# One half of the gathers in each of two stages, loaded by the sync queue instead of GpSimd

## What was changed

The first half of iteration 46, b = 0, of stages 0 and 1 is no longer gathered by GpSimd. The sync engine loads its 1024 rows one by one into `Win[0]`, each with its own DMA whose source row comes from a register; eight registers are loaded at a time from a list of source nodes. The consumers of that half read `Win[0]` and wait for the new semaphores; all later waits on `gathered[k][0]` count one half less, and the loops over iterations are split at 46.

```diff
+BY_ROW = 46
+ROW_PARTS = 2
+REGS = 8
...
+        def node_rows_at(eng, kind, c):
+            _, nodes = nc.values_load_multi_w_load_instructions(
+                row_list[0:1, ds(c, REGS)], engines=[kind], min_val=0, max_val=NODES - 1,
+                skip_runtime_bounds_check_because="sources are node numbers")
+            return list(nodes)
...
+            def load_by_row(k, table):
+                for n in range(ROW_PARTS):
+                    sp.dma_start(row_list[:], src_rows[n:n + 1, :]).then_inc(list_in, 16)
+                    sp.wait_ge(list_in, 16 * (k * ROW_PARTS + n + 1))
+                    with sp.Fori(0, BATCH) as j:
+                        for r in range(0, P, REGS):
+                            for p, n0 in enumerate(node_rows_at(sp, SP, j * P + r)):
+                                sp.dma_start(Win[0][r + p:r + p + 1, ds(n * BATCH + j, 1), :],
+                                             table[ds(n0, 1), :]).then_inc(by_row[n], 16)
...
             sp.wait_ge(rows_out, 96)
             for b in range(2):
                 load_rows3(b, b * HALF, srow_in[b])
+            load_by_row(0, x)
             for u in range(UNITS):
                 sp.wait_ge(t_ready[0], u + 1)
                 sp.dma_start(unit_rows(table1, u), unit_of(X, u)).then_inc(t_stored[0], 16)
             for m in range(2, AHEAD + 2):
                 load_ahead(m)
+            sp.wait_ge(t_stored[0], 16 * UNITS)
+            sp.wait_ge(scaled[0], BY_ROW + 1)
+            load_by_row(1, table1)
...
-            def gather_half(k, table, used, i, b):
-                pool.wait_ge(idx_ready[k][b], i + 1)
+            def gather_half(k, table, used, i, b, passed=0):
+                pool.wait_ge(idx_ready[k][b], i + 1 - passed)
                 if used is not None:
-                    pool.wait_ge(used[b], i)
+                    pool.wait_ge(used[b], BY_ROW if passed and type(i) is int else i)
...
+            def gathers_but_one(k, table, used):
+                for b in range(2):
+                    gather_half(k, table, used, 0, b)
+                with pool.Fori(1, BY_ROW) as i:
+                    for b in range(2):
+                        gather_half(k, table, used, i, b)
+                gather_half(k, table, used, BY_ROW, 1)
+                gather_half(k, table, used, BY_ROW + 1, 0, 1)
+                gather_half(k, table, used, BY_ROW + 1, 1)
+                with pool.Fori(BY_ROW + 2, ITERATIONS) as i:
+                    for b in range(2):
+                        gather_half(k, table, used, i, b, 1 - b)
...
-            gathers(0, x, scaled)
+            gathers_but_one(0, x, scaled)
             pool.wait_ge(t_stored[0], 16 * UNITS)
-            gathers(1, table1, summed[1])
+            gathers_but_one(1, table1, summed[1])
...
+                gathered_half(k, BY_ROW - 1, 0, BY_ROW + 1)
+                gathered_half(k, BY_ROW - 1, 1, BY_ROW)
+                if k == 0:
+                    for n in range(ROW_PARTS):
+                        act.wait_ge(by_row[n], 16 * BATCH * P)
+                    weigh_rows(BY_ROW, 0, Win)
+                gathered_half(k, BY_ROW, 1, BY_ROW + 1)
...
-                rows = Gw[b] if k == 0 else G[b]
+                listed = type(i) is int and i == BY_ROW and k == 1 and b == 0
+                rows = Gw[b] if k == 0 else Win[b] if listed else G[b]
...
+                elif listed:
+                    for n in range(ROW_PARTS):
+                        pe.wait_ge(by_row[n], 2 * 16 * BATCH * P)
```

More of the change, by code:

```diff
@@ L47, with gnn_program @@
 ZERO_COLS = WIDE // ZERO_PARTS
-def gnn_program(nc, x, edge_attr_t, first_dst, dst_t, src_t, weight_t, w0_t, w1, w2, e_w1, e_w2, e_w3,
+def gnn_program(nc, x, edge_attr_t, first_dst, dst_t, src_t, src_rows, weight_t, w0_t, w1, w2, e_w1, e_w2, e_w3,
                 e_wd1, e_wd2, w_last, row_vectors, e_b1, e_b2, e_bd1, out):
@@ L84, in gnn_program @@
         first = sb("first", [1, CHUNKS], i32)
+        row_list = sb("row_list", [1, BATCH * P], i32)
         rowI = sb("rowI", [P, CHUNKS], i32)
@@ L213, in gnn_program @@
         gathered = [[sem(f"gathered{k}{b}") for b in range(2)] for k in range(4)]
+        list_in = sem("list_in")
+        by_row = [sem(f"by_row{n}") for n in range(ROW_PARTS)]
         onehot = [[sem(f"onehot{k}{b}") for b in range(2)] for k in range(3)]
@@ L355, in window_starts, with gathered_before @@
             return list(starts)
+        def node_rows_at(eng, kind, c):
[3 more added lines that the diff above has]
+            return list(nodes)
+        def gathered_before(k, i, b):
+            if k > 1 or b == 1 or type(i) is int and i <= BY_ROW:
+                return i * (16 * HALF)
+            return i * (16 * HALF) - 16 * HALF
         class Steps:
@@ L618, in next_indices @@
                 i, b = LOOPED + h // 2, h % 2
-                act.wait_ge(gathered[k][b], (i + 1) * (16 * HALF))
+                act.wait_ge(gathered[k][b], gathered_before(k, i, b) + 16 * HALF)
                 if i + 1 < ITERATIONS:
@@ L623, in next_indices, with weigh_rows @@
                     indices(k + 1, b, 0)
[L625 to L632, removed]
+            def weigh_rows(i, b, rows=G):
                 act.wait_ge(summed[0][b], i)
@@ L635, in weigh_rows @@
                 for j in range(HALF):
-                    last = nc.scalar.activation(Gw[b][:, j, :], G[b][:, j, :], ACT.Copy,
+                    last = nc.scalar.activation(Gw[b][:, j, :], rows[b][:, j, :], ACT.Copy,
                                                 scale=wt[:, ds(i * 2 * HALF + b * HALF + j, 1)])
@@ L643, in _, with gathered_half, indices_ahead, indices_past_one @@
             act.wait_ge(edges_loaded, 48)
[L644 to L648, removed]
-                    weigh_rows(i, b)
+            def gathered_half(k, i, b, following):
+                act.wait_ge(gathered[k][b], gathered_before(k, i, b) + 16 * HALF)
+                act.sem_inc(gate["act"], 1)
+                indices(k, b, following)
+                if k == 0:
+                    weigh_rows(i, b)
+            def indices_ahead(k):
+                with act.Fori(0, LOOPED) as i:
+                    for b in range(2):
+                        gathered_half(k, i, b, i + 1)
+            def indices_past_one(k):
+                with act.Fori(0, BY_ROW - 1) as i:
+                    for b in range(2):
+                        act.wait_ge(gathered[k][b], i * (16 * HALF) + 16 * HALF)
+                        act.sem_inc(gate["act"], 1)
+                        indices(k, b, i + 1)
+                        if k == 0:
+                            weigh_rows(i, b)
+                gathered_half(k, BY_ROW - 1, 0, BY_ROW + 1)
+                gathered_half(k, BY_ROW - 1, 1, BY_ROW)
+                if k == 0:
+                    for n in range(ROW_PARTS):
+                        act.wait_ge(by_row[n], 16 * BATCH * P)
+                    weigh_rows(BY_ROW, 0, Win)
+                gathered_half(k, BY_ROW, 1, BY_ROW + 1)
+                with act.Fori(BY_ROW + 1, LOOPED) as i:
+                    for b in range(2):
+                        gathered_half(k, i, b, i + 1)
+            indices_past_one(0)
             def node_rows(s, u):
@@ L728, in _ @@
             turned_rows_to_acc(0)
-            indices_ahead(1)
+            indices_past_one(1)
             for h in range(LAST_HALVES):
@@ L1444, in source_broadcast, with half_sums @@
                        start=False, stop=True).then_inc(src_bc, 1)
-            def half_sums(k, i, b):
-                rows = Gw[b] if k == 0 else G[b]
+            def half_sums(k, i, b, late=True):
+                listed = type(i) is int and i == BY_ROW and k == 1 and b == 0
+                rows = Gw[b] if k == 0 else Win[b] if listed else G[b]
                 pe.wait_ge(onehot[k][b], i + 1)
@@ L1451, in half_sums @@
                     pe.wait_ge(scaled[b], i + 1)
+                elif listed:
+                    for n in range(ROW_PARTS):
+                        pe.wait_ge(by_row[n], 2 * 16 * BATCH * P)
                 else:
-                    pe.wait_ge(gathered[k][b], i * (16 * HALF) + 16 * HALF)
+                    pe.wait_ge(gathered[k][b], (gathered_before(k, i, b) if late else i * (16 * HALF)) + 16 * HALF)
                 for j in range(HALF):
@@ L1473, in sums, with iteration @@
                 tally_half(k, 0, 0)
-                with pe.Fori(1, LOOPED) as i:
-                    half_sums(k, i, 0)
+                def iteration(i, late):
+                    half_sums(k, i, 0, late)
                     tally_half(k, i - 1, 1)
-                    half_sums(k, i, 1)
+                    half_sums(k, i, 1, late)
                     tally_half(k, i, 0)
+                with pe.Fori(1, BY_ROW) as i:
+                    iteration(i, False)
+                iteration(BY_ROW, False)
+                with pe.Fori(BY_ROW + 1, LOOPED) as i:
+                    iteration(i, True)
                 tally_half(k, LOOPED - 1, 1)
@@ L1786 @@
```

(1 more changed line is left out.)

## The computation

```python
# layer 1
msgs = edge_val[:, None] * x[edge_src]
h = jax.ops.segment_sum(msgs, edge_dst, num_segments=N_NODES)
out = jax.nn.relu(jnp.einsum('nd,od->no', h, W) + b)
...
# layer 2, twice
h = x @ W
msg = h[src] * norm[:, None]
out = jax.ops.segment_sum(msg, dst, num_segments=n_nodes) + b
...
# layers 3 and 4: messages from both ends of an edge through small products, then sums by node
```

## The kernel as it stood

| | |
|---|---|
| time, median of 3 | 6147.31 us (6142.81 to 6153.4) |
| the profiled execution: time, span | 6148.63 us, 6146.4 us |
| GpSimd busy | 4466.4 us (73%) |
| TensorE busy | 3908.9 us (64%) |
| VectorE busy | 2949.5 us (48%) |
| ScalarE busy | 1056.7 us (17%) |
| chain that ended last: DMA, PE, POOL, issue | 32%, 23%, 23%, 14% |
| POOL's gathers (L549) on that chain | 19% |

### Its profile

The page is one execution under the profiler, slowest core; times in us unless marked ns, Lnnn a source line. Parts: engine busy times, 40 slices in busy tenths (PEclk is TensorE's granted clock), DMA queues, the critical chain, the costliest instruction groups (busy, mean ns, idle before and its releaser), DMA issues.

```text
span 6146.4 us, 87419 instructions
## 1 busy us (share of the span) xinstructions
PE 3908.9 (64%) x21062; PEld 3287.5 (53%) x21062; DVE 2949.5 (48%) x6773; ACT 1056.7 (17%) x3224; POOL 4466.4 (73%) x4182
## 2 busy tenths in 40 slices
PE   3434434656656555555567888888876666666664
PEld 3333334656656543333347888888654444445443
DVE  6555556555555555555565555555551111111114
ACT  2222223000000000000012111111352222222222
POOL 7777776777777767777765777777258888888884
PEclk6666556565565665555568999999985555555556
DMA  5222222211111222222224555555245555555554
GB/s 159 53 53 53 53 53 59 53 52 52 52 52 52 63 54 53 53 53 53 53 65 141 149 153 150 150 153 149 59 66 72 73 71 70 73 70 70 72 71 103
DMA packets 553911, 484.98 MB, mean 79 GB/s; under 512 B 101177, under 2 KB 480441, under 8 KB 553858
## 3 DMA queue, kind: packets, MB, share of 16 engines
q0 software_dynamic: 226304, 272.90, 23.3%
q1 hardware_dynamic: 321170, 208.24, 11.8%
q10 hardware_dynamic: 6384, 3.21, 0.2%
HBM read 399.56 MB, written 84.39 MB: 79 GB/s over the span
## 4 chain that ended last, share of the span: by engine, by line
DMA 32%; PE 23%; POOL 23%; issue 14%; DVE 4%; ACT 3%; ACTq 1%; DVEq 1%; POOLq 0%; SPq 0%
POOL space L549 19%; DMA sums<-R,RX 17%; DMA space<-table,IX 8%; PE ps L1455 8%; DMA space<-in_x,IX 4%; POOL sums L588 4%; PE ps L1581 3%; PE ps L1582 3%; PE ps L1591 2%; DMA space<-table_p,IX 2%; PE ps L1600 2%; PE ps L1580 2%; ACT space L636 2%; DVE acc L1015 1%; PE ps L1568 1%
## 5 line engine op out<-in xcount | busy, mean ns | idle before, releaser
L549 POOL DMA_INDIRECT space<-table,IX x1664 | 1584.7, 952 | 576.9 <-issue 514.1
L1455 PE MATMUL ps<-space 128*128 128x128 f32 x4992 | 1139.3, 421 | 1085.3 <-ACT space L636 555.1
L1455 PEld LDWEIGHTS ps<-space 128*128 128x128 f32 x4992 | 1064.8, 324 | 1154.2 <-issue 864.4
L588 POOL DMA_INDIRECT sums<-R,RX x832 | 1292.9, 1554 | 417.5 <-issue 182.3
L1015 DVE TENSOR_TENSOR acc<-acc,ps 128x128 f32 x2496 | 717.0, 287 | 896.8 <-PE ps L1455 638.5
L549 POOL DMA_INDIRECT space<-table_p,IX x832 | 787.2, 946 | 352.6 <-issue 279.3
L549 POOL DMA_INDIRECT space<-in_x,IX x832 | 789.2, 949 | 258.3 <-issue 252.6
L1723 PE MATMUL ps<-Mw,ET 128*128 128x128 f32 x1664 | 420.5, 432 | 464.2 <-ACT Mw L841 464.2
L1351 DVE TENSOR_TENSOR ET<-ps,srcF 128x512 f32<-128x512 f32 x196 | 135.6, 692 | 1115.3 <-PE ps L1723 1112.5
L1723 PEld LDWEIGHTS ps<-Mw,ET 128*128 128x128 f32 x1664 | 362.5, 321 | 524.7 <-ACT Mw L841 391.1
L614 ACT COPY IX<-srcI 128x8 int32 (+1 forms) x418 | 81.3, 195 | 2717.9 <-DMA space<-table,IX 1977.9
(11 more groups left out here) (215 smaller groups left out, 5615.0 us busy)
## 6 DMA issues: line engine op xcount, KB each, us to landing
space<-in_edge_attr_t SPq DMA_DIRECT2D x104, 512.0 KB
space<-table_q SPq DMA_DIRECT2D x832, 64.0 KB
space<-table_x SPq DMA_DIRECT2D x832, 64.0 KB
space<-table,IX POOLq DMA_INDIRECT x1664, 2.5
space<-in_x,IX POOLq DMA_INDIRECT x832
space<-table_p,IX POOLq DMA_INDIRECT x832
sums<-R,RX POOLq DMA_INDIRECT x832
sums<-zeros SPq DMA_DIRECT2D x30, 320.0 KB, 4.6
```

The costliest lines, as they stand in the source:

```text
L549: pool.indirect_dma_start(G[b][:, j, :], None, table, bass.IndirectOffsetOnAxis(ap=IX[b][:, j:j + 1].bitcast(u32), axis=0),).then_inc(gath ...
L588: pool.indirect_dma_start(sums_d[table], bass.IndirectOffsetOnAxis(ap=RX[q % 2][:, j:j + 1].bitcast(u32), axis=0), R[q % 2][:, j, :], None ...
L1455: last = mm(bank(2 * b, 2)[:, j * P:(j + 1) * P], rows[:, j, :], O[b][:, j, :], start=True, stop=True)
```

## On the chip

Run time stayed within half a per cent, down by 0.2%.

| | before | with the change |
|---|---|---|
| time, median of 15 runs each | 6147.41 us | 6136.0 us (6132.91 to 6141.61) |
| ratio, 95% interval | | 0.998 (0.9972 to 0.9988) |
| span of the profiled execution | 6146.4 us | 6133.8 us |
| first gather of stage 1 at | 1087.36 us | 1082.46 us (-4.90) |
| first gather of stage 2 at | 2165.95 us | 2153.88 us (-12.07) |

11.4 us less, 0.19%. In the two traces stage 0 became 4.90 us shorter and stage 1 7.17 us; all that follows took 3980.45 us before and 3979.92 us after.

A forecast was written before the change was run, and what follows sets the result against it. GpSimd's back-to-back gathers were taken to set the pace in the first two stages. Of at most 20 us, waits for buffer 1 left 5.5 + 4.2 = 9.7 us, less about 1 us for loop entries: 6138 us, range 6129 to 6147.

The forecast's parts named there:

- The offer: GpSimd's gathers, stages 0 and 1: one half of eight fewer in each saves at most 2 x 10.0 = 20 us.
- What is given back: Gather (46,1) waits until buffer 1 has been read: about 4.5 us lost in stage 0, 5.8 us in stage 1.
- The sum: Gain left over stages 0 and 1 after GpSimd's waits: roughly 5.5 + 4.2 = 9.7 us.
- new loop entries: GpSimd's loops, split at iteration 46: entering the additional loops may cost 1 us or so.
- The row loads: Sync queue: 0.63 us a row, 650 us for 1024 rows, against 920 us before they are needed; off the path.
- The way to slower: Sync queue: two dynamic addresses make a row 1 us, list some 100 us late per stage, about 6340 us; slower 0.10.

## Looking back

### Why the prediction was right, and where one step missed

**The main cause.** The change takes eight gathers off GpSimd in each of two stages in which GpSimd runs without a pause, 10 us each, and gets about half back, because the gather after the one left out goes into the same buffer as the gather before it and must wait until that buffer has been read: GpSimd idled once for 5.28 us in stage 0 (released by ScalarE's weighing) and once for 6.25 us in stage 1 (released by TensorE's matmuls), where 0.30 us is usual. With that one half gathered into a third buffer both waits were gone, the kernel took 6126.21 us against 6148.13 us, and stage 0 became 9.87 us shorter instead of 4.90.

**The offer.** Eight gathers fewer in each of two stages were forecast to offer at most 2 x 10 us. Right: with the waits gone, by the third buffer, the two stages together were 20.32 us shorter.

**What is given back.** The gather behind the gap was forecast to wait until its buffer had been read: 4.5 us lost in stage 0 (landing, index copy, weighing) and 5.8 us in stage 1 (landing, matmuls). Right in kind and near in size: 4.98 and 5.95 us. Stage 0's was half a microsecond short. From the weighing's end at 932.86 to the next gather's start at 933.68 the signal and the issue took 0.8 us, and between the index copy and the weighing ScalarE stood for another 0.24 us; the sum had only about 0.2 us for both.

**The sum.** The forecast was 9.7 us, less 1 us for new loop entries. 11.4 us were measured (interval 7 to 17 us). Stage 0 gave 4.9 us where 5.5 were forecast, stage 1 7.2 us where 4.2 were. The excess in stage 1 can't be put down to the change: 10.0 - 5.95 = 4.0 us of the 7.17 are its own; 1.2 us are gathers drawn out less (busy time above 0.944 us a gather: 14.2 us before, 13.0 after), 1.1 us the idle time above 0.30 us a gather under "issue" (5.8 us before, 4.7 after), 0.9 us the way from the last gather to the next stage's first (24.79 us before, 23.90 after). Such things differ from run to run: in the four profiled kernels with the same single wait in stage 1 (the change; the half loaded by one DMA; the half left out at iteration 44; the same with the rows' places as constants) that stage gave 7.17, 5.67, 6.87 and 4.04 us. That the total came within 3 us of the forecast is therefore in part luck. The 1 us for new loop entries does not show: where GpSimd's loop was split, the first gathers of the three halves behind the one that waited started after the usual 0.30 us in both stages (in stage 0 at 943.65, 953.64 and 963.63 us).

**The row loads.** They were forecast at 0.63 us each, 650 us in all, with 920 us of time before the rows are needed. This step missed. A row took 0.855 us, the 1024 rows took 874 us, and the last one was issued at 943.95 us; ScalarE stood idle for them for 12.45 us. The price had been read from loads of which one address comes from a register; here both do. With the place in the buffer as a constant a row took 0.52 us. The conclusion, that the loads are off the path, held in stage 0 by luck: the gathers of iteration 47, b = 1, needed a buffer that was weighed after the late rows; that weighing ended at 950.20 us, 0.82 us more are needed for the signal and the issue, and the gathers' turn came at 953.64 us, 2.6 us later. (In stage 1 the last row was issued at 1967.98 us, some 50 us before TensorE came to it at 2020.71 us.) With the half left out at iteration 44 instead of 46 GpSimd waited 36.24 us for a buffer that was weighed after the same loads, and the kernel took 6171.18 us against 6148.13 us. At 46 the lateness is free: with one DMA of 512 KB of consecutive rows in place of a stage's 1024 row loads ScalarE's idling was gone, and the kernel took 6136.42 us against 6148.13 us, ratio 0.9982, no different from the change's 0.998. So the 12% of the chain that ended last, which the profile with the change puts under the sync engine's issues, was no price.

**The way to slower.** Rows that take 1 us each were named as the strongest way to a slower kernel, about 100 us per stage. It didn't come, but a row's 0.855 us lies nearer to that than to 0.63 us, and the 36.24 us with the half left out at iteration 44 show that the mechanism is real.

**What the landing costs.** After a gather ended, 1.6 us passed until ScalarE saw its data (928.39 to 929.98). The Trainium skill's page "DMA: Bandwidth & Descriptors", section "Anatomy of one DMA — SWDGE (gpsimd) path", puts the fixed cost of a DMA that GpSimd issues at about 2.0 us and most of it into completion. The trace comes near: 2.5 us from the start of the last gather (927.45) to the index copy, 1.6 us of them after the gather's end. It is time that another buffer hides, and that came into the open here.

### What to carry to other kernels

Work taken out of a rotation of two buffers breaks the alternation: the two neighbours of the gap share a buffer, and the landing and the reading that the missing work had hidden come into the open; give one neighbour another buffer, as the run with a third buffer did, or take out both halves, which no run here tried. Price a new stream of small DMAs by rows with the same number of run-time addresses, and compute what margin is left, since a stream that is off the path with 2.6 us to spare is on it after the next change. A large share of an engine in the chain that ended last is a lead, not a price, until a run without that work shows the time.

### What the runs showed that was not expected

Some of stage 1's gathers are drawn out, from 0.94 to as much as 1.39 us, and nearly all of them start while a certain VectorE multiplication is under way. From the timeline of the kernel before (L992 multiplies two SBUF tiles):

```profile
1706.50 0.61 DVE L992 TENSOR_TENSOR ET<-ET,wt 128x441 f32<-128x441 f32 x1
1706.54 1.39 POOL L549 DMA_INDIRECT space<-table,IX  x1 [0.30 <-issue]
...
1736.82 0.56 DVE L992 TENSOR_TENSOR ET<-ET,wt 128x392 f32<-128x392 f32 x1
1736.93 1.26 POOL L549 DMA_INDIRECT space<-table,IX  x1 [0.30 <-issue]
...
1777.32 0.56 DVE L992 TENSOR_TENSOR ET<-ET,wt 128x392 f32<-128x392 f32 x1
1777.57 1.13 POOL L549 DMA_INDIRECT space<-table,IX  x1 [0.30 <-issue]
```

In all three the gather ends 0.81 or 0.82 us after the multiplication does, whenever it began, as if it could start its work only then. So it is for 45 of the 48 gathers of over 1 us in that stage, to 0.03 us. Gathers that start in the last 0.11 us of the multiplication take 0.94 or 0.95 us as usual. Not every VectorE operation does this: 109 gathers that start well inside L966 or L990, 1.2 us long and with one of their two inputs in PSUM, all took 0.94 or 0.95 us. In the whole of stage 1 the drawing out came to about 14 us (799.6 us busy against 832 x 0.944 us, the mean in the stage after, where L992 doesn't run). The Trainium skill's page "SBUF — State Buffer", section "SBUF: two separate sides", says that a VectorE operation with two SBUF inputs and a GpSimd operation that reads SBUF exclude each other: whichever starts first has the shared port pair for its whole instruction, and the other one waits. The gathers above agree, as the gather reads its indices from SBUF. The other way round the trace differs: the 41 multiplications that start 0.14 us or more into a gather took their usual 0.56 or 0.61 us, as here:

```profile
1756.34 0.94 POOL L549 DMA_INDIRECT space<-table,IX  x1 [0.30 <-issue]
...
1757.04 0.56 DVE L992 TENSOR_TENSOR ET<-ET,wt 128x392 f32<-128x392 f32 x1
```

A running gather thus doesn't hold the multiplication up for its whole duration. No run here took the multiplication away, so the cause of the drawing out is argued and not shown.
